# Clearing the expert slots in eight pieces during the first stage, and one scatter of rows per attention step

### What is the reference?

```python
xn  = layernorm(x)
y   = xn + token_diffusion(layernorm(xn) * ln1_w + ln1_b) * gamma1   # softmax over -(q_n - q_m)^2, 16 heads
att = y + channel_diffusion(layernorm(y) * ln2_w + ln2_b) * gamma2   # the same between channels, 8 groups
p   = softmax(xn @ router_W + router_b); e = argmax(p)               # one expert of 8 per token
ffn = p[e] * (relu(xn @ W1[e] + b1[e]) @ W2[e] + b2[e])
out = x + att + ffn
```

### Which lines change?

`x_slots` is cleared by eight DMAs in the first stage, seven of 5 tiles and one of 4, in place of one DMA of 39 tiles at the start of the second stage. Those of groups 0 to 5 stand at the end of SyncE's work for their group; the last two stand between the second load of the stack (`fill_stack(sp, 0, 1)`) and the last stores of the stage. Each scatter now waits until TensorE has done one more attention step: scatter t waits for `av_done` of 18 + t. The copies of V for pair 1 are moved by as much, one ahead of the scatters and one into their middle.

```diff
+                def clear_slots(G, tiles):
+
+                    sp.dma_start(x_slots[bass.ds(G * (GT + 1) * P, tiles * P), :].rearrange("(k p) d -> p k d", p=P),
+                                 zero.unsqueeze(1).broadcast_to([P, tiles, D])).then_inc(slots_zeroed, 16)
+
...
                 for G in (0, 1):
                     keep(G, G)
                     load_x(G + 2, G)
-                    if G == 1:
+                    if G == 0:
+                        sp.wait_ge(zero_made, 1)
+                    else:
                         store_q(0, 0)
+                    clear_slots(G, GT + 1)
...
                         store_q(G - 1, 1 - par)
                         store_w(G - 2, par)
+                        clear_slots(G, GT + 1)
...
                 fill_stack(sp, 0, 1)
+                clear_slots(GROUPS - 2, GT + 1)
+                clear_slots(GROUPS - 1, SLOT_TILES - (GROUPS - 1) * (GT + 1))
                 store_w(GROUPS - 2, 0)
                 store_q(GROUPS - 1, 1)
                 store_w(GROUPS - 1, 1)
...
-                sp.wait_ge(zero_made, 1)
-                sp.dma_start(x_slots.rearrange("(k p) d -> p k d", p=P),
-                             zero.unsqueeze(1).broadcast_to([P, SLOT_TILES, D])).then_inc(slots_zeroed, 16)
...
                 pool.wait_ge(routed, 1)
-                pool.wait_ge(slots_zeroed, 16)
+                pool.wait_ge(slots_zeroed, 16 * GROUPS)
                 for par in range(2):
                     pool.wait_ge(xn_kept[par], 32 * GROUPS // 2)
+                copy_v(1, 0)
                 for t in range(TILES):
                     if t == TILES // 2:
-                        copy_v(1, 0)
+                        copy_v(1, 1)
+                    pool.wait_ge(av_done, TB + 2 + t)
                     nc.gpsimd.indirect_dma_start(x_slots, bass.IndirectOffsetOnAxis(ap=pos_u[:, t:t + 1], axis=0),
                                                  XN[:, t], None).then_inc(scattered, 16)
-                copy_v(1, 1)
```

### What did one profiled run look like?

How to read it: one execution, slowest core, us unless ns; L and a number is a source line. 1 busy time by engine, 2 the same in 40 slices (tenths; PEclk the granted TensorE clock), 3 DMA queues, 4 the chain that set the end, 5 groups by cost and what they waited for, 6 DMA issues and landing times. The chain is left out here.

```text
span 1509.7 us, 27347 instructions
## 1 busy us (share of the span) xinstructions
PE 1417.1 (94%) x9285; PEld 690.4 (46%) x9285; DVE 412.0 (27%) x1041; ACT 1064.5 (71%) x1167; POOL 201.7 (13%) x222
## 2 busy tenths in 40 slices
PE   5987999999999999999999999999999999996988
PEld 3653222224444444444444444444444444443877
DVE  8994200001111111111111111111111111111986
ACT  2445999997777777777777777777777777773221
POOL 5662440000000000000000000000000000000870
PEclk9998999999999999999999999999999999998999
DMA  4668432833263544546454454462635445520323
GB/s 136 211 202 243 124 93 34 236 51 98 92 153 89 145 118 107 156 99 165 99 133 131 99 151 112 130 131 87 159 87 144 119 103 160 127 91 32 106 90 112
DMA packets 119865, 186.99 MB, mean 124 GB/s; under 512 B 20208, under 2 KB 89520, under 8 KB 116624
## 3 DMA queue, kind: packets, MB, share of 16 engines
q1 hardware_dynamic: 114880, 172.92, 43.2%
q0 software_dynamic: 4944, 13.51, 3.0%
HBM read 150.43 MB, written 31.75 MB: 121 GB/s over the span
## 5 line engine op out<-in xcount | busy, mean ns | idle before, releaser
L917 ACT ACTIVATE shared<-ps 128x1024 f32<-128x1024 f32 x1024 | 982.1, 1023 | 262.5 <-PE ps L1078 260.8
L1093 PE MATMUL ps<-shared,work 128*17 128x512 f32 x4096 | 499.9, 597 | 0.4
L1078 PE MATMUL ps<-mov,stat 52*128 52x512 f32 x2048 | 421.8, 464 | 36.8 <-ACT shared L917 25.2
L1078 PEld LDWEIGHTS ps<-mov,stat 52*128 52x128 f32 x2048 | 166.5, 184 | 406.1 <-ACT shared L917 384.6
L988 DVE TENSOR_SCALAR work<-ps,work 128x128 f32<-128x128 f32 x312 | 109.6, 351 | 576.3 <-PE ps L1150 561.4
L1093 PEld LDWEIGHTS ps<-shared,work 128*17 128x17 f32 x4096 | 89.4, 96 | 219.8 <-issue 202.6
L1150 PE MATMUL ps<-work,XNW 128*128 128x128 f32 x1248 | 180.6, 287 | 0.0
L1150 PEld LDWEIGHTS ps<-work,XNW 128*128 128x128 f32 x1248 | 151.0, 191 | 57.0 <-issue 57.0
L1132 PE MATMUL ps<-XNW,work 128*128 128x256 f32 x624 | 161.8, 382 | 0.0
L873 POOL DMA_DIRECT2D y_slots<-work x39 | 21.2, 542 | 849.8 <-DVE work L980 849.8
L1132 PEld LDWEIGHTS ps<-XNW,work 128*128 128x128 f32 x624 | 106.4, 191 | 12.8 <-issue 4.8
(11 more groups left out here) (167 smaller groups left out, 797.7 us busy)
## 6 DMA issues: line engine op xcount, KB each, us to landing
XNW<-in_L_ffn_W_dram SPq DMA_DIRECT2D x78, 1024.0 KB, 7.0
stat<-q_parts SPq DMA_DIRECT2D x192, 128.0 KB
mov<-q_parts SPq DMA_DIRECT2D x192, 64.0 KB
xg<-in_L_attn_x_dram SPq DMA_DIRECT2D x16, 512.0 KB, 4.9
q_parts<-XNW SPq DMA_DIRECT2D x16, 512.0 KB, 3.6
x_slots<-work SPq DMA_DIRECT2D x1, 4992.0 KB, 17.4
early<-x_slots SPq DMA_DIRECT2D x39, 128.0 KB, 2.2
early<-in_L_ffn_b_dram SPq DMA_DIRECT2D x39, 128.0 KB, 9.0
```

The costliest lines, as they stand in the source:

```text
L917: nc.scalar.activation(probs[:, s % DEEP, half * 1024:(half + 1) * 1024], ps[:, 2 * half:2 * half + 2].rearrange("p a b -> p (a b)"), ACT. ...
L1078: last = nc.tensor.matmul(ps[:, 2 * half + r], stat[rows, hh, m * P:(m + 1) * P], mov[rows, hh, half * 512:(half + 1) * 512], start=True, ...
L1093: last = nc.tensor.matmul(ps[32 * j:32 * j + VW, AV], Vh[:, hh, m], probs[:, s % DEEP, j * 512:(j + 1) * 512], start=(m == 0), stop=(m == ...
```

### How fast was the old version?

| | |
|---|---|
| time, median of 3 runs | 1512.85 us (1511.65 to 1513.13) |
| the profiled execution | 1511.93 us, its span 1509.7 us |
| PE busy (matmul) | 1417.1 us, 94% |
| ACT busy | 1064.5 us, 71% |
| DVE busy | 412.0 us, 27% |
| POOL busy | 201.7 us, 13% |
| ACT line 917 (exponentials), 1024 times | 982.1 us, mean 1023 ns |
| POOL line 883 (scatters), 32 times | 31.2 us, mean 975 ns |
| DMA engines busy, of a core's 16, 126 to 136 us | 0.96 |
| the same, 136 to 146 us | 1.03 |
| granted clock of TensorE, 126 to 136 us | 0.82 |
| the same, 136 to 146 us | 0.67 |

### What happened to the run time?

The edit hardly moved the run time (+0.25%).

The changed kernel takes 1516.27 us, median of 17 runs (1514.97 to 1517.01); the kernel before takes 1512.41 us beside it, also 17 runs (1511.56 to 1513.30). The ratio is 1.0025, with a 95% interval of 1.0018 to 1.0033: slower by 3.86 us, the interval being 2.7 to 5.0 us. The profiled execution took 1515.77 us, its span is 1514.3 us (before: 1511.93 and 1509.7 us).

The account below looks back on a forecast made before the run. It took ScalarE and TensorE in turn to pace the attention and SyncE's issues to end the first stage. Scatters 0, issue 0.8 and hold-up 1.7 gave +2.5 us, less about 0.2: 1515.2 us, range 1511.5 to 1519.0 us.

Parts of the forecast that it names:

- The likeliest case: Whole kernel: time within 0.2% of the kernel before, chance 0.50; slower had 0.38, faster by over 0.2% had 0.12.
- The issue of the two pieces: End of first stage, SyncE's queue: issuing the last two clearing DMAs ahead of the last stores costs at least 0.8 us.
- The hold-up of the stores behind the transfers: End of first stage: of 4.0 us of transfers of the two pieces, some 1.7 us hold up the last stores' issue.
- A cleaner start of the second stage: First attention steps: taking the clearing out of the second stage gains about 0.2 us, at most about 1 us.
- The first six pieces are hidden: First stage: six clearing DMAs cost nothing, as VectorE is mostly busy and loads are issued a group ahead.
- The spacing of the scatters is neutral: Attention, second stage: one scatter per step gains and costs nothing; the last goes at some 235 us, expert loads from 274.
- The strongest way to the other side: Last stores not held up, first attention steps and late loads regain over 0.8 us: about 1509.5 us; faster had 0.12.

### Why was the prediction right in its mechanism and sign, and two fifths short in size?

The change clears `x_slots` by eight DMAs in the first stage and not by one of 39 tiles in the second, and lets one scatter go per attention step. The main cause of the measured outcome: two of the eight clearing DMAs (1152 KB) stand in SyncE's queue right ahead of the last stores of the first stage, and SyncE's issues are what ends that stage. In the trace of the changed kernel their own issue puts the stores back by 1.02 us and their transfers stretch the issue of those stores from 4.87 to 7.71 us, together 3.86 us, and TensorE's wait ahead of the second stage grew by as much, from 7.14 to 11.00 us. The medians differ by 3.86 us as well (1516.27 against 1512.41 us, interval 2.7 to 5.0 us); that the two agree to the hundredth is chance. With these two DMAs alone moved behind the stage the kernel took 1512.30 us, and with them moved to an idle gap of SyncE's some 20 us earlier 1511.95 us, against 1512.13 us for the kernel before on the same chip.

Point by point:

- **Forecast: 1515.2 us, 2.3 us (0.16%) slower than the then known 1512.85 us, most likely within 0.2%, range 1511.5 to 1519.0 us.** Measured: 0.25% slower (0.18% to 0.33%), inside the range. The likeliest case was missed by little: I gave it 0.50, and 0.38 to slower than that, and the interval reaches to both sides of 0.2%.
- **The issue of the two pieces, forecast as 2 x 0.39 = 0.8 us.** Measured 1.02 us. The 0.39 us was that of one DMA alone; the two took 0.97 us to issue, and the gaps beside them make up the rest. Two pieces of one tile each put the stores back by 0.89 us.
- **The hold-up of the stores behind the transfers, forecast as 1.7 us of a full 4.0 us.** This is the term that failed: it measured 2.84 us. I took 1.7 of the 4.0 us, less than half, without a row to say so; some seven tenths showed up in the issues. A better share stood in the trace of the kernel before: the clearing of 17.4 us held up the very next issue for 10.97 us, 0.63 of it. By that share the hold-up would have been an estimated 2.5 us, and with the 0.8 us of the two issues 3.3 us in all. The share isn't fixed, and part of the transfers does not show: with 9 tiles (4.0 us at 17.4 us for 39) the issues behind were 2.84 us longer, with the same 9 tiles ahead of the constants of the second stage 2.45 us (0.13 + 0.72 + 0.85 + 0.67 + 0.08 over their usual 0.39, 0.40, 0.46, 0.46 and 0.47 us), with 7 tiles ahead of these constants (3.1 us) 2.12 us (1.40 + 0.66 + 0.06), with 2 tiles ahead of the stores (0.9 us) 0.07 us, and with all 39 tiles ahead of the constants (17.4 us) 14.1 us (10.57 + 0.82 + 0.85 + 0.70 for the first four, 1.20 for the rest).
- **A cleaner start of the second stage, forecast as 0.2 us gained.** There was none. Exponentials 7 to 10 start 8.54 us behind TensorE's first matmul of the stage in the trace before (135.14 to 143.68 us), with the 17.4 us transfer running beside them, and 8.56 us in the changed kernel (139.56 to 148.12 us), without it. So the burst is not what makes those steps slow. As said in the forecast, they go with the clock: it was granted at 0.50, the 1.2 GHz level, for the first 6 us of the stage in both, and at 1.00 from about 8 to 10 us. The Trainium skill (TensorE: Matmul & The Clock Gate, "Part 1: The HAM clock gate") has two levels, 1.2 and 2.4 GHz, the lower one after idle time, and the traces agree: TensorE had been idle for 7.14 and 11.00 us.
- **The first six pieces are hidden.** Right: with all six in the first stage and only the last two moved away the ratio was 1.0000 (0.9991 to 1.0009). The profiled execution of the changed kernel did reach the tail 0.56 us late, but that is most likely the clock of one execution. At 30 to 34 and 34 to 38 us it was granted 0.63 and 0.52 of full speed, against 0.93 and 0.64 in the trace before. The kernel with two small pieces has the same code up to the tail; its execution was granted 0.82 and 0.75 there and came to that point 0.02 us late. The kernel with the last two pieces some 20 us earlier had 1.00 and 1.00 and came 1.14 us early, though it had issued all eight.
- **The spacing of the scatters is neutral.** Right: alone it took 1512.46 us against 1512.13 us, ratio 1.0000 (0.9991 to 1.0009), and ScalarE's steps past the scatters stand 0.07 us from where they stood. In the changed kernel the last scatter starts at 242.8 us (I had some 235 us), and the first expert tile is loaded only at 278.95 us.
- **The strongest way to the other side, a faster kernel because the stores are not held up and the burst is gone.** It needed stores that aren't held up and first steps that regain time, and neither held. Even with no piece ahead of the stores and no burst the kernel took 1511.95 us, ratio 0.9998 (0.9989 to 1.0007).

Left open: why a part of the transfers in front (0.8 to 1.6 us for 2 to 9 tiles, 3.3 us for 39) doesn't lengthen the issues behind. These few values are not enough to say whether it goes by packets, bytes or what is issued behind. It doesn't bear on the main cause.

### What carries over to other kernels?

Where a stage ends when the last engine has finished its program, look at which engine that is: an engine that only issues DMAs can be it, and then each DMA put ahead of its last ones costs its issue, and a large one much of its transfer too (2.84 of some 4.0 us here), though nobody waits for its data. The same DMAs some 20 us earlier, where the issuing engine waits for a semaphore, or behind the end of the stage, cost nothing that could be measured. A transfer that was in nobody's way, as the 17.4 us clearing was, gives nothing back when it is taken out. And where the trace before shows what a large DMA does to the issue right behind it, take the share from there.

### What did the runs show of the hardware?

- The issue of a DMA depends on what was issued before it. The issue of `wo` (one of the constants of the second stage, 256 KB) took 10.97 us behind 4992 KB, 1.80 us behind 896 KB, 1.12 us behind 1152 KB in two DMAs (with 1.31 and 1.13 us for the two after it) and 0.40 us with no clearing DMA just ahead. The issue of the DMA of 4992 KB itself took 0.39 us. A long issue in the profile can be the fault of the DMA before.
- The same code is granted a different clock in different executions. The kernel before and the one with the scatters alone spaced have the same first stage; at 30 to 34 and 34 to 38 us they were granted 0.93 and 0.64 against 0.86 and 0.71, at 116 to 121 us 1.00 against 0.78, and VectorE's first stage ended at 129.98 against 131.68 us. Over all six traces, with the same work for TensorE, the granted clock at 34 to 38 us was 0.50, 0.52, 0.64, 0.71, 0.75 and 1.00, and VectorE's end lies between 128.89 and 131.68 us. In a comparison of two single traces this looks like an effect of the change; here it is most likely 0.56 us of the 4.42 us.
